# Rows of x loaded as whole batches, and the bias loads moved behind the first gathered loads

### Which function is being tuned?

```python
x = x + L0(x)   # softmax(cond) picks 2 of 8 experts for each batch, with weights; plus one shared expert
                # expert: (gelu(x @ gate) * (x @ up)) @ down, hidden width 1024
x = x + L1(x)   # x @ W_b + bias, W_b = sum_g cond[b, g] * weight[g] * mask
x = x + L2(x)   # x @ W_base + b_base + 2 * sum_e cond[b, e] * (x @ A_e) @ B_e, rank 16
x = x + L3(x)   # argmax(cond) picks 1 of 8 experts: (silu(up) * gate) @ down with biases, hidden width 512
```

### What does the change do?

A load of x brings one batch, 64 columns for each of two depth halves and each of 128 partitions. Before, the two halves were written 128 columns apart in `xraw`, in pieces of 256 B; now each batch lies in one piece of 512 B for each partition, and ScalarE and VectorE read `xraw` through a view with the order turned back (`raw_by_depth`). Beside that, `load_chosen` can wait for the stores of the last two places after it has read its slot numbers (`last`), and the four bias loads are issued after the first gathered loads and one store instead of ahead of them.

```diff
--- before.py
+++ after.py
@@ -293,6 +293,13 @@
                 at, engines=[engine.engine], min_val=0, max_val=top,
                 skip_runtime_bounds_check_because="the routing bounds what the table holds")[1]
 
+        def by_depth(t):
+            return t.rearrange("p (c j s) -> p c j s", c=DC, j=2)
+
+        def raw_by_depth(p):
+
+            return xraw[p].rearrange("p (j c s) -> p c j s", c=DC, j=2)
+
         def by_chunk(t):
             return t.rearrange("p (k a t) -> p k a t", k=4, a=4)
 
@@ -312,8 +319,8 @@
 
                 for j in range(2):
                     b = 2 * g + j if batches is None else batches[j]
-                    dst = xraw[p].rearrange("p (c j s) -> p c j s", c=DC, j=2)[:, :, j, :]
-                    sp.dma_start(dst, xT[bass.ds(b, 1)].rearrange("a p c s -> p (a c) s")).then_inc(xraw_in[p], 16)
+                    sp.dma_start(xraw[p][:, P * j:P * (j + 1)], xT[bass.ds(b, 1)].rearrange("a p c s -> p (a c s)"))\
+                        .then_inc(xraw_in[p], 16)
 
             def home_x(pair):
 
@@ -384,12 +391,14 @@
                     sp.dma_start(mixed0_w[k], w0[bass.ds(e, 1), :, (3 * half + i) * PIECE:(3 * half + i + 1) * PIECE]
                                  .rearrange("a p n -> p (a n)")).then_inc(mixed0_in[i], 16)
 
-            def load_chosen(n, u, buffer, after=None):
+            def load_chosen(n, u, buffer, after=None, last=()):
 
                 slots = [s for i in range(4)
                          for s in table_values(sp, slots_of[0:1, bass.ds(8 * u + 2 * i, 2)], SLOTS0 - 1)]
                 if after is not None:
                     sp.wait_ge(x1_done, after)
+                for r, at in enumerate(last):
+                    sp.wait_ge(stored[r], 16 * at.stored)
                 for i in range(4):
                     for w in range(2):
                         sp.dma_start(chosen_in[buffer][w][S * (i % 2):S * (i % 2) + S, i // 2, :],
@@ -466,15 +475,13 @@
             read_hidT(NR0 - 1, 1, 1, LAST_TWO[1])
             store_chosen(S1 - 3, 1, place(NR0 - 3))
             load_late(1)
+            load_chosen(0, 0, 0, last=LAST_TWO)
+            store_chosen(S1 - 2, 0, LAST_TWO[0])
             for dst, src in ((b12, b1), (b2s, b2)):
                 sp.dma_start(dst, src.rearrange("(a d) -> a d", a=1).broadcast_to([P, D])).then_inc(biases_in, 16)
             for c in range(DC):
                 sp.dma_start(b1c[:, c:c + 1], b1[P * c:P * (c + 1)].rearrange("(p a) -> p a", a=1))\
                     .then_inc(biases_in, 16)
-            for r in range(2):
-                sp.wait_ge(stored[r], 16 * LAST_TWO[r].stored)
-            load_chosen(0, 0, 0)
-            store_chosen(S1 - 2, 0, LAST_TWO[0])
             sp.wait_ge(down_done, 2 * S1)
             load_mix(0, 0)
             store_chosen(S1 - 1, 1, LAST_TWO[1])
@@ -1271,9 +1278,9 @@
                 if free is not None:
                     act.wait_ge(up_done, free)
                 if mixed:
-                    act.activation(xm[:, 0:P], xraw[p][:, 0:P], ACT.Copy).then_inc(xh_done, 1)
+                    act.activation(xm[:, 0:P].rearrange("p (j s) -> p j s", j=2), raw_by_depth(p)[:, 0], ACT.Copy).then_inc(xh_done, 1)
                     return
-                act.activation(xh[xset][p], xraw[p], ACT.Copy).then_inc(xh_done, 1)
+                act.activation(by_depth(xh[xset][p]), raw_by_depth(p), ACT.Copy).then_inc(xh_done, 1)
 
             def gelu(h, n2, first=False, n=512, squares=None):
                 act.wait_ge(gate_done, n2 + 1)
@@ -1796,9 +1803,9 @@
             def split_x(g, p, xset=1, mixed=False):
                 dve.wait_ge(xh_done, g + 1)
                 if mixed:
-                    dve.tensor_copy(xm[:, P:D], xraw[p][:, P:D]).then_inc(xl_done, 1)
+                    dve.tensor_copy(xm[:, P:D].rearrange("p (j s) -> p j s", j=2), raw_by_depth(p)[:, 1]).then_inc(xl_done, 1)
                     return
-                TT(xl[xset][p], xraw[p], xh[xset][p].bitcast(F32), ALU.subtract).then_inc(xl_done, 1)
+                TT(by_depth(xl[xset][p]), raw_by_depth(p), by_depth(xh[xset][p].bitcast(F32)), ALU.subtract).then_inc(xl_done, 1)
 
             def hidden(h, n2, turned=None, lows=None):
 
```

### What does the profiler show before the change?

One profiled execution on the slowest core, in us unless ns is written; L12 is line 12 of the kernel. 1 busy time (PEld: TensorE's weight loads), 2 busy tenths in 40 slices (PEclk: granted clock), 3 DMA queues, 4 the chain that ended last, 5 costly groups with the idle time before them and its releaser, 6 DMA issues.

```text
span 1151.4 us, 25095 instructions
## 1 busy us (share of the span) xinstructions
PE 1118.7 (97%) x6894; PEld 958.2 (83%) x6895; DVE 706.8 (61%) x1255; ACT 495.3 (43%) x965; POOL 461.2 (40%) x296
## 2 busy tenths in 40 slices
PE   8999999999899999999998999999999999999998
PEld 6999997788687788878786888889999998878876
DVE  6776676766667576666756676555555555444433
ACT  5356633444343443434333444432222223566664
POOL 3177588405427036180817390100000002887840
PEclk9999999999999999999998999989999999999999
DMA  7269777968779778788788885466644547667753
GB/s 206 75 216 321 281 258 231 278 208 267 208 218 279 225 233 260 239 256 273 225 245 253 249 274 171 140 173 175 165 132 132 136 129 258 205 204 229 234 162 87
DMA packets 257110, 244.94 MB, mean 213 GB/s; under 512 B 89216, under 2 KB 216448, under 8 KB 254976
## 3 DMA queue, kind: packets, MB, share of 16 engines
q1 hardware_dynamic: 217616, 160.39, 47.2%
q0 software_dynamic: 13680, 49.81, 14.6%
q10 hardware_dynamic: 25728, 33.56, 8.2%
HBM read 176.59 MB, written 67.11 MB: 212 GB/s over the span
## 4 chain that ended last, share of the span: by engine, by line
PE 74%; DMA 10%; POOL 5%; DVE 4%; issue 3%; SPq 2%; ACT 1%; POOLq 0%; DVEq 0%; ACTq 0%
PE bank L754 12%; PE bank L755 12%; PE bank L756 12%; PE bank L844 7%; PE bank L1192 6%; PE bank L1221 4%; PE bank L843 3%; DMA squares<-acc 3%; PE bank L1033 2%; PE bank L775 2%; PE bank L1170 2%; DMA FS<-squares 2%; DMA squares<-X 2%; PE bank L895 2%; POOL W L602 2%
## 5 line engine op out<-in xcount | busy, mean ns | idle before, releaser
L600 POOL TENSOR_TENSOR W<-raw,one 128x1024 fp32r<-128x1024 f32 x79 | 150.2, 1901 | 526.6 <-DVE acc L1904 241.3
L754 PE MATMUL bank<-W,RS 128*128 (+1 forms) x512 | 203.5, 397 | 10.3 <-DVE RS L1801 3.2
L1284 ACT ACTIVATE FS<-bank 128x512 f32<-128x512 f32 (+1 forms) x200 | 115.1, 575 | 208.6 <-DVE X L1832 144.9
L755 PE MATMUL bank<-W,RS 128*128 (+1 forms) x512 | 201.2, 393 | 0.0
L756 PE MATMUL bank<-W,RS 128*128 (+1 forms) x512 | 200.8, 392 | 0.0
L602 POOL TENSOR_TENSOR W<-raw,W 128x1024 fp32r<-128x1024 f32 x79 | 191.0, 2417 | 6.2
L844 PE MATMUL bank<-W,RS 128*128 x480 | 172.3, 399 | 4.6 <-DVE RS L1837 4.6
L1837 DVE TENSOR_TENSOR RS<-bank,RS 128x512 fp32r<-128x512 f32 x120 | 82.1, 684 | 96.8 <-ACT RS L1306 96.1
L754 PE MATMUL bank<-RS,W 128*128 128x256 f32 x448 | 130.0, 290 | 1.0 <-DVE RS L1801 1.0
L754 PEld LDWEIGHTS bank<-W,RS 128*128 128x128 f32 x512 | 97.2, 190 | 36.4 <-issue 14.7
L755 PE MATMUL bank<-RS,W 128*128 128x256 f32 x448 | 127.3, 284 | 0.0
(11 more groups left out here) (239 smaller groups left out, 2159.3 us busy)
## 6 DMA issues: line engine op xcount, KB each, us to landing
raw<-in_w POOLq DMA_DIRECT2D x87, 512.0 KB, 5.1
acc<-in_w SPq DMA_DIRECT2D x70, 512.0 KB, 5.5
routing<-squares SPq DMA_DIRECT2D x68, 256.0 KB, 4.0
mixes<-acc SPq DMA_DIRECT2D x16, 1024.0 KB, 6.2
W<-mixes SPq DMA_DIRECT2D x16, 1024.0 KB, 6.2
squares<-X ACTq DMA_DIRECT2D x60, 256.0 KB, 3.3
squares<-acc ACTq DMA_DIRECT2D x60, 256.0 KB, 4.7
FS<-squares SPq DMA_DIRECT2D x52, 256.0 KB, 4.1
```

What stands on the lines that cost most here:

```text
L600: pool.tensor_tensor(hi, raw[:, k, :], ones_like(PIECE), ALU.mult).then_inc(done, 1)
L754: pe.matmul(ps, ah, bh, start=(i == 0), stop=False)
L755: pe.matmul(ps, ah, bl, start=False, stop=False)
L1284: act.activation(gl[h][:, 0:n], gate_ps[h][:, 0:n], ACT.Gelu_apprx_tanh).then_inc(gelu_done, 1)
```

### How long did it take before?

| | before |
|---|---|
| median of 3 runs | 1145.42 us (1140.33 to 1146.44) |
| profiled execution | 1153.0 us, span 1151.4 us |
| TensorE matmul busy | 1118.7 us (97%) |
| VectorE, ScalarE, GpSimd busy | 706.8, 495.3, 461.2 us |
| mean granted TensorE clock | 0.991 |
| DMA packets | 257110, of which 89216 under 512 B |
| loads of x into `xraw` | 200 of 64 KB, 3.2 us from issue to landing (median) |

### What did the forecast say?

The prediction took TensorE, busy for 97% of the span, as the bound. Its terms, all at the first late unit, summed to a gain of 1.3 to 4 us, likely 2.5: 1142.8 us, range 1138.5 to 1146.5.

### Faster or slower?

New time over old: 0.9956, so close to no change.

The changed kernel took 1141.24 us (median of 20 runs, 1135.27 to 1147.83), the kernel before 1146.22 us (20 runs, 1140.33 to 1155.25). The ratio is 0.9956, interval 0.9938 to 0.9974: a gain of 5.0 us or 0.44%, small but clear of the spread. The profiled execution took 1146.77 us, the one of before 1153.0 us. One profile is one execution, and executions of one kernel lie 12 to 15 us apart here, so the medians carry the verdicts and the profiles the mechanism.

A forecast was written before the change was run, and what follows sets the result against it.

The forecast's parts named there:

- The loads of x are waited for only 1.9 us, so the layout gives nothing.: x loads: ScalarE, which reads them first, waits only 1.9 us in all, so the new layout was given no gain.
- The layout halves the packets of the x loads.: x loads: the new layout halves their packets; this was given no gain in time.
- Nothing against the permuted reads.: ScalarE's and VectorE's reads of x: same element counts, so no cost was charged.
- The bias loads behind the gathered loads bring the join 1.26 us sooner, and 1.3 to 4 us in all.: First late unit: gathered loads start about 2.0 us sooner, the last add limits this to 1.26 us; sum 1.3 to 4.
- the half clock behind it: Behind the first late unit's stop: some sixteen matmuls at 0.41 us; a stop under 3 us may spare about 1 us.
- a matter of chance: The join's first step, 2.64 us against 0.69 for its second: may gain or lose about 2 us by its timing.
- It ends slower if the bias loads hold up the mix load and stop TensorE 3 us more.: First late unit: TensorE stops 3 us more, its clock down again, 1149 us; slower by over 0.5% had chance 0.08.

### Why the number held and the reason did not

The forecast was 1142.8 us, within 0.5% of before, and 1141.24 us was measured, so time and verdict held. That was luck. The reason did not hold: the new order of the loads, which was to give the gain, gave none, and the new layout of x, which was to give nothing, gave all of it. The two errors, 2.5 us too much for the one and 5 us too little for the other, partly cancel.

**The main cause.** In every routed group the hidden values go to memory and come back turned, and SyncE issues the read-backs in one line with the loads of x. The new layout is issued in 348 ns where the old one took 576, twice for a group, so 0.46 us less stand ahead of the second read-back. It lands sooner, ScalarE and VectorE make the turned values sooner, and TensorE stops less: 7.5 us in the routed groups in place of 12.3, in one execution of each, and without the stretches at the lower clock that followed some of those stops (granted clock 0.83 from 290 to 300 us and 0.76 from 618 to 632 us). In these two executions the routed stage was 10.0 us shorter, 4.8 us of it stops and 5.1 us clock. The runs show it from both sides. The layout alone, in the old order, had the ratio 0.9943 (0.9922 to 0.9964) to the kernel before. The old layout with one table reading of about 0.49 us taken from SyncE in every routed group, and with the packets as they were, had 0.9947 (0.9921 to 0.9973). The new layout with four issues for a group in place of two took 27.6 us more than the kernel before (ratio 1.0265), though part of that arose behind the routed groups.

**"The loads of x are waited for only 1.9 us, so the layout gives nothing."** This is the step that failed. It asked who waits for the load, and the answer was right: ScalarE waited 1.2 us in all after, 1.9 us before. It did not ask what stands behind the load on the queue that issues it. SyncE's waits had the answer: for the second read-back it was ready in only 22 of 68 groups, and in the other 46 the write had landed while it was still at its own work. ScalarE's waits for the read-backs, 110.1 us in all, said that this mattered at times. It is SyncE's time to spare that went with the gain, and not that count: the five kernels with the gain had 202 to 240 us of waits for the writes, the three without it 183 to 193 us, while the layout alone gained all at 21 of 68 groups. The Trainium skill, "DMA: Bandwidth & Descriptors", section "Issuing engines are not separate DMA queues", calls the time that a sequencer takes to start a DMA "usually small relative to the DMA itself". That agrees with the trace here (348 ns beside 3.1 us to landing), and it was the smaller of the two that counted.

**"The layout halves the packets of the x loads."** True and without weight. The old layout cut into 128 B pieces has 51,200 more packets and took 1147.42 us beside 1147.33 us, and the old layout without the table reading gained as much as the change with no packet fewer to speak of (257,109 of 257,110).

**"Nothing against the permuted reads."** Right: ScalarE's copy of x took 406 ns before and 407 ns after, VectorE's subtraction 383 and 384 ns (medians in the routed groups).

**"The bias loads behind the gathered loads bring the join 1.26 us sooner, and 1.3 to 4 us in all."** The join is VectorE's sum of x and the gathered results of the routed groups at the start of a late unit, in two steps, and TensorE stands still until it is made. VectorE's wait for the gathered rows did shrink, from 1.26 to 0.42 us, but TensorE's stop only from 4.29 to 3.90 us, and the half clock behind it stayed. The forecast had seen that one step of the join took 2.64 us against 0.69, and left it as a matter of chance. It is not: GpSimd's split of the L2 weights, two instructions, begins when the last routed group is done, and the step of the join beside the second of them ended 0.54 us behind it in the kernel before and 0.55 us behind it after, whenever the rows had come. All that could be gained was the short step that stood behind the long one. The term was 1.3 to 4 us; the new order alone measured 1.0016 (0.9988 to 1.0044). Two runs that bound it, the whole change at 0.9956 and the layout alone at 0.9943, give it nothing either, and the layout alone, in the old order, has the stop of 3.90 us too.

**"It ends slower if the bias loads hold up the mix load and stop TensorE 3 us more."** The mix load was not what they held up: it was issued at 738.74 us, and the join ended at 741.57 for another reason. But the bias loads stand ahead of the last store of routed rows too, and the gathered loads of the second late unit wait for that store. VectorE waited 3.11 us for them where it had not waited before, and TensorE stopped 2.04 us behind it. All five profiled kernels with the new order have this wait, of 1.4 to 4.8 us, with a stop of 0.3 to 3.8 us; none of the four with the old order has it. So in this pair of executions the order gave 0.39 us in the first unit and took 2.0 us in the second.

What stays open: how the 5.0 us between the medians divide into stops and clock. The profiles are single executions that lie up to 6.8 us above or 3.1 us below their medians, and the periods of low clock differ from one to the next. The converse of the table reading, half a microsecond given back to SyncE in the changed kernel, was not measured at that size.

### What carries over to other kernels?

When a change alters a load, ask two questions of the profile: who waits for its data, and what is issued behind it on the same queue. In an issuing engine's waits, add up how long it waited for the events that its next transfers need: that is its time to spare. Where it did not wait, the event was over and its own issues and table readings held the transfer up, and a few tenths of a microsecond for a group count. And when loads are moved behind others, look at what comes behind them in turn: here the bias loads came to stand ahead of a store that the next unit's loads wait for. Before a stop is shortened by an earlier load, look at what the other engines do in the stretched instruction: here GpSimd's split set the end of the long step, whatever the load did.

### What did the runs show of the hardware?

- The issue of a load on SyncE went by the shape of the transfer, and neither with the number of its pieces nor with its bytes. For 64 KB: 128 rows of 512 B took 348 ns, 128 rows of 2 pieces of 256 B 576 ns, 128 rows of 4 pieces of 128 B 577 ns. For 32 KB, 64 rows of 512 B took 478 ns, longer than 128 such rows. For 256 KB, a read-back in 128 rows of 4 pieces of 512 B, it took 378 ns. The Trainium skill, "Perfetto Trace Analysis", section "DMA Instruction — HWDGE (DVE, Sync)", has the reported issue last until all descriptors have been generated and the sequencer's semaphore increments are made. If that time only grew with the number of pieces, it would have come out longer for the 128 B pieces than for 256 B, and the measurement shows it equal.
- A table reading of one value took 281 ns on SyncE, one of two values 488 ns (medians).
- The loss grew faster than the gain, which I had not expected. The change took 0.46 us of SyncE's time from each of 68 routed groups and gained 5 us. Four issues added about 1.6 us to each (2.47 us in place of 0.88 for two) and took 27.6 us more than before, so about 33 us more than the changed kernel, over six times the gain; part of it arose behind the routed groups.
